# Fourth item gated ahead of a statistics and a sum, two weight loads and one gather issued later

**Trace summary.** One profiled execution on the slowest core, in us unless ns is written; L12 is line 12 of the kernel. 1 busy time (PEld: TensorE's weight loads), 2 busy tenths in 40 slices (PEclk: granted clock), 3 DMA queues, 4 the chain that ended last, 5 costly groups with the idle time before them and its releaser, 6 DMA issues.

```text
span 194.3 us, 3767 instructions
## 1 busy us (share of the span) xinstructions
PE 180.9 (93%) x1087; PEld 102.6 (53%) x1087; DVE 144.4 (74%) x415; ACT 114.5 (59%) x210; POOL 114.6 (59%) x184
## 2 busy tenths in 40 slices
PE   6787999988999999999999999999999999999960
PEld 2363654433444454444444446657777777777730
DVE  4999999797666666997788664676778887785470
ACT  4566788555457855467666456354766777576310
POOL 5578788862455562233377664474876767775431
PEclk9999999999999999999999999999999999999995
DMA  3998667879699897555569999467799999999951
GB/s 80 369 307 274 183 131 191 187 181 157 138 230 194 207 211 158 108 108 108 107 149 201 212 239 206 84 170 159 107 130 144 138 130 119 132 142 132 124 104 62
DMA packets 59827, 31.63 MB, mean 163 GB/s; under 512 B 53105, under 2 KB 53105, under 8 KB 59810
## 3 DMA queue, kind: packets, MB, share of 16 engines
q1 hardware_dynamic: 54994, 18.58, 49.7%
q0 software_dynamic: 4816, 12.85, 31.4%
HBM read 10.71 MB, written 7.86 MB: 96 GB/s over the span
## 4 chain that ended last, share of the span: by engine, by line
PE 70%; DMA 8%; DVE 7%; POOL 7%; issue 3%; ACT 3%; POOLq 1%; DVEq 0%
PE z_ps L783 6%; PE actT_ps L783 6%; PE y_ps L783 6%; PE ffn_b L765 6%; PE ffn_b L783 5%; PE ffn_a L765 5%; PE actT_ps L788 3%; PE y_ps L788 3%; PE z_ps L788 3%; DMA hT<-h_split 3%; PE ffn_b L788 3%; PE ffn_b L769 3%; DMA actT<-act_split 3%; PE ffn_a L769 2%; PE z_ps L765 2%
## 5 line engine op out<-in xcount | busy, mean ns | idle before, releaser
L500 POOL DMA_INDIRECT out<-scaled,row_index x14 | 22.3, 1594 | 11.1 <-ACT scaled L610 4.6
L404 POOL TENSOR_SCALAR var_eps<-item_stats_t 128x1 f32<-128x1 f32 x19 | 9.7, 508 | 30.2 <-DVE item_stats_t L1149 30.0
L429 POOL DMA_INDIRECT xg<-x_rows,row_index x19 | 20.0, 1054 | 5.1 <-issue 4.0
L564 ACT ACTIVATE act_split<-act 128x512 f16<-128x512 f32 x19 | 11.9, 628 | 14.8 <-DVE act L1174 14.8
L765 PE MATMUL ffn_a<-w_split,hT 128*128 128x316 f16 x88 | 18.7, 296 | 0.0
L765 PE MATMUL ffn_b<-w_split,hT 128*128 128x314 f16 x88 | 18.4, 296 | 0.1
L442 POOL DMA_INDIRECT out<-xg,row_index x14 | 14.7, 1048 | 5.3 <-issue 3.0
L572 ACT ACTIVATE h<-xg,item_centre,item_rstd 128x512 f32<-128x512 f32 x18 | 14.5, 804 | 3.1 <-POOL item_centre L414 3.0
L594 ACT ACTIVATE expd<-logits,neg_max 128x6 f32<-128x6 f32 x16 | 4.8, 300 | 18.6 <-DVE neg_max L1326 18.6
L585 ACT ACTIVATE h<-xg,centre,rstd 128x512 f32<-128x512 f32 x16 | 12.8, 801 | 3.4 <-POOL centre L489 3.4
L783 PE MATMUL z_ps<-ct_split,hT 128*128 x56 | 13.2, 379 | 0.0
(11 more groups left out here) (235 smaller groups left out, 470.8 us busy)
## 6 DMA issues: line engine op xcount, KB each, us to landing
ct_stage<-ct SPq DMA_DIRECT2D x4, 1024.0 KB, 7.1
w_stage<-w_ffn SPq DMA_DIRECT2D x4, 315.0 KB, 4.7
hT<-h_split SPq DMA_TRANSPOSE x30, 4.0
xg<-x_rows,row_index POOLq DMA_INDIRECT x19, 3.8
actT<-act_split SPq DMA_TRANSPOSE x19, 3.8
out<-xg,row_index POOLq DMA_INDIRECT x16, 3.2
up_stage<-w_up SPq DMA_DIRECT2D x1, 224.0 KB
out<-scaled,row_index POOLq DMA_INDIRECT x14
```

The costliest lines, as they stand in the source:

```text
L429: nc.gpsimd.indirect_dma_start(cols(xg, q), None, x, bass.IndirectOffsetOnAxis(row_index[:, q:q + 1], 0)).then_inc(x_landed[q], 16)
L500: nc.gpsimd.indirect_dma_start(out, bass.IndirectOffsetOnAxis(row_index[:, q:q + 1], 0), scaled[t % 3][:], None, compute_op=ALU.add).then_ ...
L564: nc.scalar.activation(act_split[q % 2][:, 0:D], act[:], ACT.Copy).then_inc(act_hi_ready, 1)
```

**Old kernel.**

- time, median of three runs: 196.81 us
- the profiled execution: its time, its span: 196.11 us, 194.3 us
- TensorE busy, granted clock: 180.9 us (93%), 0.987 of full
- VectorE, ScalarE, GpSimd busy: 144.4, 114.5, 114.6 us
- TensorE busy from 36 to 47 us: 9.55 of 11 us
- TensorE busy from 47 to 70, from 70 to 110 us: 22.91 of 23, 40.00 of 40 us
- share of the 16 DMA engines, 36 to 47 and 47 to 70 us: 0.93, 0.96
- issue to landing, median: weight load, `hT` transpose, `actT` transpose, gather: 4.7, 4.0, 3.8, 3.8 us

**Reference program.**

```
n = layernorm(x)
e = expert of the token's id                     # 4 experts
y = (silu(n @ ctx[e].T) * (n @ ctx[e].T)) @ ctx[e].T
x = x + tanh(g_xattn) * y
h = layernorm(x)
w = top-2 of softmax(h @ W_router + b_router)    # 6 experts
f = h @ W_base + b_base + (h @ A_s) @ B_s + sum_e w[e] * (h @ A_r[e]) @ B_r[e]
out = x + tanh(g_ffn) * f
```

**Patch.** Three moves in the start-up part. On SyncE the last two loads of feed-forward weights go behind the transpose of item 7's rows, and their wait goes. On GpSimd the gather of item 9 goes behind the root of item 7. On VectorE the statistics of item 6 go ahead of the low part of item 5, item 3 is gated and split ahead of the sums of items 0 and 1 (one of them now between the gating and the low part), and the statistics of item 7 go behind the gating of item 4 and the low part of item 6.

```diff
@@ sync
             transpose_act(0)
             transpose_act(1)
-            sp.wait_ge(hT_done, 5)
-            load_w(2)
-            load_w(3)
             transpose_act(2)
             transpose_h(5)
             transpose_act(3)
             transpose_h(6)
             transpose_act(4)
             transpose_h(7)
+            load_w(2)
+            load_w(3)
             for q in range(FIRST_STEADY, ITEMS):
@@ gpsimd
             gather(8)
             scale_tables()
             item_root(6)
+            item_root(7)
             gather(9)
-            item_root(7)
             item_root(8)
             gather(10)
@@ vector
             act_lo(2)
             hT_lo(4)
+            first_rows(6)
             h_lo(5)
-            first_rows(6)
+            activate(3)
             add_product(0)
-            activate(3)
+            act_lo(3)
             add_product(1)
-            act_lo(3)
-            first_rows(7)
             activate(4)
             h_lo(6)
+            first_rows(7)
             act_lo(4)
             activate(5)
             first_rows(8)
```

**Estimate beforehand.** The prediction took TensorE to set the time: waits of 0.66 and 0.88 us make 1.54 us, less 0.3 us for the loads, so 1.2 us won. It forecast 195.6 us, from 195.0 to 196.9.

**After the run.** The kernel now needs 0.72% more time.

The changed kernel takes 198.62 us (median of 22 runs) beside 196.69 us before (22 runs). The ratio to the kernel before is 1.0072, with a 95% interval from 1.0046 to 1.0097: about 1.4 us slower, where 1.2 us faster was forecast. The ratios leave out executions more than 1.5% above the fastest of their kernel, which the medians count (22 of the 58 with the two loads issued at the new time, 2 of the 13 with them one step earlier, 3 of the 104 with them at the old time); the traces of experiments two, three, five and six are of such executions, so they show where waits stand, and their sizes hold for those executions alone.

The account below looks back on a forecast made before the run.

Parts of the forecast that it names:

- TensorE sets the time: From the steady loop to the second phase TensorE runs without a gap; earlier idle carries through, at most 1.54 us to win.
- the wait of 0.88 us: Before item 3's second product: gating starts 1.4 us earlier, at about 38.4, covering most of the 0.88 us gap.
- The wait of 0.66 us: Before item 2's second product: with two 315 KB loads gone from ahead of its transpose, most of the 0.66 us closes.
- The loads at their new place cost 0.3 us: Loads just ahead of item 5's transpose, issued at 51.26: 0.3 us taken off the gain.
- item 5's slack of 2.8 us: Item 5's transpose, landing in 3.4 us, leaves some 2.8 us before its product at 57.45; a load's landing takes 4.7 us.
- The way to the other side: Loads delay transposes of items 5 to 8 by 4.7 us, TensorE stalls about 1.9 us: 197.2 us; chance of slower 0.18.

Follow-up runs that it names:

- experiments two: The kernel before with only the last two weight loads moved behind the transpose of item 7's rows: ratio 1.0020, median 197.45 us.
- three: The changed kernel with the same two loads issued at nearly the same time from ScalarE's queue instead of SyncE's: ratio 1.0009, median 197.84 us.
- five: The changed kernel with the two loads one step earlier, behind the transpose of item 4's gated tile: ratio 0.9977, median 196.42 us.
- six: The changed kernel with the up-projection's loads (226 KB) moved ahead of the transpose of item 7's rows: ratio 1.0040, median 198.88 us.

**Why the prediction was wrong.**

The main cause of the measured 0.72% is the new place of the two weight loads. With the loads put back ahead of the transpose of item 2, and all else as changed, the kernel is 0.61% faster than before; so moving them in this kernel costs 1.0072 / 0.9939, or 1.3%, some 2.6 us. The trace of the changed kernel shows 2.08 us of it as two waits right behind the loads: 0.83 us for the transpose of item 5's gated tile and 1.25 us for that of item 8's rows, which took 8.43 us from issue to landing. With the loads put back neither wait is there, and the latter transpose takes 3.9 us.

**TensorE sets the time, and idle time ahead of the loop is carried to the end.** Right. From 70 to 110 us it is busy 40.00 of 40 us in both traces, and the differences made up to 62.8 us (2.75 us) come out nearly whole at the end (2.6 us between spans of 196.9 and 194.3 us).

**VectorE's new order closes the wait of 0.88 us before the second product of item 3.** Right. The statistics went into the idle stretch, gating follows 0.62 us after the low part begins, where it took 2.07 us, and the wait is gone. Done alone, the new order makes the kernel 0.64% faster (0.31 to 0.97%), 1.3 us.

**The wait of 0.66 us before the second product of item 2 closes, since the loads leave the queue ahead of its transpose.** This failed in the changed kernel: the wait grew to 1.35 us. Its trace shows that the reasoning was too simple. The transpose is issued at 36.8 us, and the DMA engines are all but idle around it, as the rows by window of the changed kernel show (last three columns: granted clock, DMA share, GB/s):

```profile
35.00:36.00 1.00, 1.00 (x6) 0.40 (x5) 1.00 (x1) 0.63 (x1) 0.89 (x2) 1.00 0.00 0
36.00:37.00 1.00, 1.00 (x6) 0.48 (x5) 1.00 (x3) 0.06 (x1) 0.90 (x1) 1.00 0.00 0
37.00:38.00 1.00, 1.00 (x7) 0.46 (x5) 0.97 (x2) 0.97 (x2) 0.93 (x1) 1.00 0.01 3
```

and it still takes 5.3 us to land, where it took 4.6 with the loads just ahead. With the loads put back the wait is 0.69 us. So in these two traces the loads did not make this transpose late. Why it took longer without them isn't settled. With the loads moved alone the wait was 0.23 us, with the loads one step earlier 0.63, and with them on ScalarE's queue 1.25, so it isn't a fixed price of the move.

**The loads at their new place cost 0.3 us.** This is the step that turned the sign: 2.08 us of waits. The prediction set item 5's slack of 2.8 us against a load's landing of 4.7 us and took off only 0.3 us, because the two overlap. The profile before had a number against it: the DMA engines were busy 0.96 of the time from 47 to 70 us, so 630 KB more had little room. Where the loads stood before, there was room: from 33 to 38 us the share is 0.84 with them (kernel before) and 0.19 without them (changed kernel), while from 51 to 56 us, where they went, it was 1.03 before they came. The share alone doesn't tell whether TensorE waits, though: with the loads put back it is 1.01 from 47 to 70 us, and TensorE idles there for no transpose. The prediction also looked only at the transpose right behind the loads, while the larger wait is that of the next one. The way to the other side that it named (all transposes of items 5 to 8 late by 4.7 us, a stall of 1.9 us, 197.2 us) came near the stall in size, at items 5 and 8 alone and with median landings some 2 us longer instead of 4.7; it had too little weight, and too little time, since the 0.66 us were still credited.

Whether the transposes are late for standing behind the loads in one queue, or for sharing full DMA engines with them, is settled in part. With the loads issued from ScalarE's queue at about the same time the transpose of item 5's gated tile is no longer late, but that of item 8's rows still takes 8.4 us, with only transposes ahead of it in its queue, and the gathers of 50 to 60 us take 7.7 us in the middle, where with the loads put back they take 4.8. That kernel measured 0.09% above the kernel before, beside 0.72% with the loads on SyncE's queue. So both seem to play a part, and in that one trace sharing alone is enough for waits. That the engines had more to do isn't shown by their share: from 51 to 56 us it is 0.83 in the changed kernel, beside 1.03 before, though the medians to landing are longer. The Trainium skill, "DMA: Bandwidth & Descriptors", section "Issuing engines are not separate DMA queues", says that transfers started by the scalar, sync or gpsimd engine run on the same 16 DMA engines and interleave; the landings of 7.7 and 8.4 us agree. How large each part is stays open: with the up-projection's 226 KB taken out of the stretch the kernel measured 0.40% above the kernel before, with an interval from -0.03 to 0.84%, which fits either.

**The later tenth gather.** The prediction gave it no term, and it makes no measurable difference: VectorE's order without it measured 0.64% faster, with it 0.61%.

The parts don't add up: VectorE's order alone is 0.64% faster, the loads moved alone 0.20% slower (-0.11 to 0.52%), both together with the gather 0.72% slower. A reason that the traces offer is that either move alone closes the wait before item 3, so its gain can be had once only while the stalls behind the loads are paid in full; that covers 0.88 us of a gap of 2.3 us (1.16%). The wait before the second product of item 2, 0.23 us with the loads moved alone and 1.35 us in the changed kernel, would cover 1.1 us more, if these two executions stand for the others, which isn't shown.

**What to carry to other kernels.**

A load with no deadline nearby still has a place in a queue and takes time of shared engines. Before moving it, look at the DMA share of the few microseconds that it leaves and of those where it will run, not only at the slack of the next transfer. Here the first were nearly idle without the loads (0.19) and the second full without them (1.03), the transfers behind landed some 2 us later in the median, and the larger wait was for the second of them. When a change has several moves, cost each against the same base, and count a wait that two of them close once.

**What the runs showed of the hardware.**

- A DMA transpose of 128 x 1024 f16 took from 3.1 to 8.4 us to land in one execution of the changed kernel, median 3.9 for the rows. The one of 8.4 us had two loads of 315 KB and another transpose just ahead in its queue, and its issue alone took 3.28 us of SyncE's queue; with the loads put back the same transpose landed in 3.9 us, 1.92 of them its issue.
- With the DMA engines idle a transpose whose issue lasted from 36.8 to 38.0 us moved almost nothing in that time: a share of 0.01 from 37 to 38 us, and 1.07 in the microsecond after.
- The same two loads, issued at 51.6 and 51.3 us of their executions, took SyncE's queue 1.05 us and ScalarE's 2.76 us; ScalarE's next activation came after 2.24 us of idle time.
- With the loads one step earlier TensorE idled 2.29 us, and the eight matmuls behind it took 3.45 us instead of 1.89: the granted clock was 0.50 (1.2 GHz) from 58 to 60 us, after 1.00 (2.4 GHz) up to 57, as the rows by window of that run show (third from last column). An idle time of 2.61 us, with the loads moved alone, was not followed by this: the next eight matmuls took 1.90 us at a granted clock of 1.00.

```profile
56.00:57.00 1.00, 0.00 (x0) 0.00 (x0) 0.73 (x2) 0.44 (x1) 0.69 (x2) 1.00 1.03 174
57.00:58.00 1.00, 0.36 (x1) 0.21 (x2) 0.49 (x1) 0.00 (x0) 0.57 (x1) 0.70 1.23 275
58.00:59.00 1.00, 1.00 (x4) 0.40 (x3) 0.89 (x3) 0.00 (x0) 0.02 (x1) 0.50 1.26 405
59.00:60.00 1.00, 1.00 (x4) 0.34 (x3) 0.00 (x0) 0.00 (x0) 0.80 (x3) 0.50 0.98 318
```
